# Two PSUM banks for the experts, one copy of the attention output a step, query spread and hats in smaller pieces, one transpose of the gates

### Which function is being tuned?

```python
# layer 0: deformable attention, 4 groups, 9 taps, on a group-normed image
qkv = conv2d(x @ w_qkv + b_qkv, w_dw, groups=3 * c)
for i in range(G):                     # dilation 1, 3, 5, 7
    off = conv1x1(pconv(q_img, pconv_off_w[i]), w_off[i], b_off[i])
    k_list.append(deform_sample(kv[0, :, i], off, mask, dil, dil * PAD))
    v_list.append(deform_sample(kv[1, :, i], off, mask, dil, dil * PAD))
attn = softmax(einsum('bgnc,bgckn->bgnk', qf, ks_))
x = x + einsum('bgnk,bgckn->bgnc', attn, vs_) @ w_proj + b_proj
# layer 1a: causal linear attention on layer-normed tokens
q, k = elu(q) + 1, elu(k) + 1
t = t + einsum('bti,btij->btj', q, cumsum(k v)) / (einsum('bti,bti->bt', q, cumsum(k)) + 1e-6)
# layer 1b: 8 experts, the best two by the router
top_p, top_i = top_k(softmax(ln(t) @ router_w + router_b), 2)
t = t + sum over the two of  top_p / sum(top_p) * (ln(t) @ expert_w[e] + expert_b[e])
```

### What does the change do?

- The experts' first halves stay in PZ and the second halves go to PY, so that each bank has one reader. The phases of the experts move from 28-35 to 30-37, and a turn ends with phase 48. The second layer norm's transpose and the router move from PY to PX. The first product of a turn into PY waits until the next turn's numerators have been read.
- The gates of four tiles are transposed in one matmul, and the experts' biases are added by one matmul with a block-diagonal `be_sb` (32 x 512) in place of four.
- The attention outputs of a step's eight units lie side by side in PO and are copied once a step.
- The query of the step after next is spread in four pieces over the last four units of a step, a step earlier than before; the load of the next band's query is issued a step earlier. The two operations on the hats stand in two units. The last chunk's copy stands ahead of the turns' work on ScalarE.

```diff
 SLOTS = SLOTS_A + UNITS * (STEPS + 2)
-FIRST_TURN, TURN, LAST_PHASE = SLOTS_A + 61, 16, 46
+FIRST_TURN, TURN, LAST_PHASE = SLOTS_A + 61, 16, 48
 TURNS = B * BANDS
...
-OWN = (3, 3, 2)
+OWN = (8,)
 OWN_AT = [(g_, sum(OWN[:g_]), k_) for g_, n_ in enumerate(OWN) for k_ in range(n_)]
...
-        be_sb = sb("be_sb", [E, C])
+        be_sb = sb("be_sb", [4 * E, 4 * C])
...
                   (s_row[:, 2 * C:], br.rearrange("(a n) -> a n", a=1))]
-        loads_after_zero = []
+        loads_after_zero = [(be_sb[E * j:E * j + E, 128 * j:128 * j + 128], be) for j in range(4)]
         for g in range(G):
...
                         sp.wait_ge(v_out, b * V_OUT + V_OUT)
-                    if t % 4 == 3 and 0 <= t and t + 1 < STEPS:
-                        load_qj((t + 1) // 4)
+                    if t % 4 == 2 and t + 2 < STEPS:
+                        load_qj((t + 2) // 4)
                     if 2 <= t < STEPS:
...
                         nc.gpsimd.tensor_tensor(lneg[k], lneg[k], lrs[k], ALU.mult).then_inc(std_ready[k], 1)
-                    if phase in (30, 32, 34, 36):
-                        j = (phase - 30) // 2
+                    if phase in (32, 34, 36, 38):
+                        j = (phase - 32) // 2
                         ch = Chain(pool, pool_c, U, CHAIN_P)
...
                         pe.wait_ge(ln_ready, U + 1)
+                        if U:
+                            pe.wait_ge(logit_ready, U)
                         turned(PX, ln, lnT_ready)
...
                         if done > 0:
-                            pe.wait_ge(ex_scaled, 4 * done)
                             pe.wait_ge(ex_used, 4 * done)
...
                         turned(PX, qk[:, 512:1024], kt_ready)
-                        if U:
-                            pe.wait_ge(logit_ready, U)
+                        done = U if u == 0 else U - 1
+                        if done > 0:
+                            pe.wait_ge(ex_scaled, 4 * done)
                         pe.wait_ge(at_free, b * MISC + 2 * min((u + 1) // 2 + 1, ROUNDS - 1))
...
                         pe.wait_ge(ln2_ready, U + 1)
-                        turned(PY, ln2, ln2T_ready)
+                        if u < BANDS - 1:
+                            pe.wait_ge(dve_c1, (U + 1) * CHAIN_C1 + 1)
+                        turned(PX, ln2, ln2T_ready)
                     if phase == 19:
...
                         for j in range(4):
-                            ins = mm(PY[:, E * j:E * j + E], q4(ln2T[U % 2], j), wr_sb[:, :], start=True, stop=True)
+                            ins = mm(PX[:, E * j:E * j + E], q4(ln2T[U % 2], j), wr_sb[:, :], start=True, stop=True)
                         ins.then_inc(route_ready, 1)
...
                         else:
-                            pe.wait_ge(ex_scaled, 4 * U)
                             pe.wait_ge(ex_used, 4 * U)
-                        for j in range(4):
-                            ins = mm(PZ[0:E, 128 * j:128 * j + 128], rw[:, E * j:E * j + E], ident[:, :], start=True, stop=True)
-                        ins.then_inc(gateT_ready, 1)
+                        mm(PZ[0:4 * E, 0:128], rw, ident[:, :], start=True, stop=True).then_inc(gateT_ready, 1)
                     if phase == 26:
                         pe.wait_ge(gateT_copied, U + 1)
-                        for j in range(4):
-                            ins = mm(q4(PZ, j), wT[:, 128 * j:128 * j + 128], be_sb[:, :], start=True, stop=True)
-                        ins.then_inc(bias_c, 1)
-                    if 28 <= phase < 36:
-                        k = phase - 28
-                        j, h = divmod(k, 2)
-                        if k == 0:
+                        mm(PZ[:, :], wT, be_sb[:, :], start=True, stop=True).then_inc(bias_c, 1)
+                    if 30 <= phase < 38:
+                        j, h = divmod(phase - 30, 2)
+                        if h:
+                            if j:
+                                pe.wait_ge(ex_scaled, 4 * U + j)
+                            elif u < BANDS - 1:
+                                pe.wait_ge(dve_c1, (U + 2) * CHAIN_C1)
+                        elif j:
+                            pe.wait_ge(ex_used, 4 * U + j)
+                        else:
                             pe.wait_ge(acc_ready, U + 1)
-                        elif h:
-                            pe.wait_ge(ex_used, 4 * U + j + 1)
-                        else:
-                            pe.wait_ge(ex_scaled, 4 * U + j)
-                        mm(PZ[:, :], q4(ln2T[U % 2], j), we_sb[:, 512 * h:512 * h + 512], start=True, stop=True).then_inc(ex_ready, 1)
+                        mm((PZ, PY)[h][:, :], q4(ln2T[U % 2], j), we_sb[:, 512 * h:512 * h + 512], start=True, stop=True).then_inc(ex_ready, 1)
...
                         pe.wait_ge(v_in[v % 2], (b * (STEPS // 2) + v // 2 + 1) * V_IN)
-                    at_unit = OWN_AT[n][2]
-                    if unit == ALL_UNITS - 1:
-                        pe.wait_ge(o_copied, b * (len(OWN) * STEPS) + groups_until(unit - 2))
+                    out = 128 + HC * OWN_AT[n][2]
                     pe.wait_ge(t_copied, b * (2 * ALL_UNITS) + 2 * unit + 2)
                     for k in range(CHUNKS):
-                        for h in range(STRIPS // PACK):
-                            at, p = HC * (4 * n + k) + VRUN * PACK * h, 32 * PACK * h
-                            out = 128 + 128 * at_unit + p
-                            ins = mm(PO[p:p + 32 * PACK, out:out + 32 * PACK],
-                                     keysT[unit % 2][0:KEYS, 128 * k + p:128 * k + p + 32 * PACK],
-                                     view(vt[v % 2][0:KEYS, at:at + 1], [[VRUN, PACK], [1, HC]]),
-                                     start=k == 0, stop=k == CHUNKS - 1)
+                        for j in range(STRIPS):
+                            at, p = VRUN * j + HC * (4 * n + k), PIX * j
+                            ins = mm(PO[p:p + PIX, out:out + HC], keysT[unit % 2][0:KEYS, 128 * k + p:128 * k + p + PIX],
+                                     vt[v % 2][0:KEYS, at:at + HC], start=k == 0, stop=k == CHUNKS - 1)
                     ins.then_inc(o_ready, 1)
...
                         dst = PY
-                        turns_before = b * BANDS + max(2 * a - 1, 0)
+                        turns_before = b * BANDS + max(2 * a - 2, 0)
                         if turns_before:
-                            pe.wait_ge(logit_ready, turns_before)
+                            pe.wait_ge(ex_scaled, 4 * turns_before)
                         if k:
...
                             score(h, n - (UNITS - AHEAD))
-                        if a is not None and n in (2, 3):
-                            attn_turn(a, n - 2)
+                        if a is not None and n in (3, 4):
+                            attn_turn(a, n - 3)
                         turns(slot_of(b, t, n))
...
                         act.wait_ge(ln2T_ready, U + 1)
-                        A(ln2T[U % 2], PY[:, :], ACT.Copy).then_inc(ln2T_copied, 1)
+                        A(ln2T[U % 2], PX[:, :], ACT.Copy).then_inc(ln2T_copied, 1)
                     if phase == 20:
...
                         act.wait_ge(gateT_ready, U + 1)
-                        A(wT, PZ[0:E, :], ACT.Copy).then_inc(gateT_copied, 1)
-                    if phase in (29, 31, 33, 35):
-                        j = (phase - 29) // 2
+                        A(wT, PZ[0:4 * E, 0:128], ACT.Copy).then_inc(gateT_copied, 1)
+                    if phase in (31, 33, 35, 37):
+                        j = (phase - 31) // 2
                         if j < 2:
...
                         for e in range(4):
-                            ins = A(q4(late_ex[j % 2], e), q4(PZ, e), ACT.Copy, scale=rw[:, E * j + 4 + e:E * j + 5 + e])
+                            ins = A(q4(late_ex[j % 2], e), q4(PY, e), ACT.Copy, scale=rw[:, E * j + 4 + e:E * j + 5 + e])
                         ins.then_inc(ex_scaled, 1)
...
                     A(hat[h % 3], hat[h % 3], ACT.Abs).then_inc(absd, 1)
+
+                def hats_done(h):
+
                     act.wait_ge(absd, b * STEPS + h + 1)
...
-                def spread_q(h):
+                def spread_q(h, j):
                     i, g = divmod(h, G)
-                    if g == 0:
+                    if g == 0 and j == 0:
                         act.wait_ge(qj_in, b * (64 * ROUNDS) + 64 * i + 64)
-                    if h >= 2:
+                    if h >= 2 and j == 0:
                         act.wait_ge(s_mm, b * ALL_UNITS + UNITS * (h - 1))
-                    for j in range(STRIPS):
-                        r = slice(32 * j, 32 * j + 32)
-                        ins = A(view(qbd[h % 2][r, PIX * j:PIX * j + 1], [[128, PATCHES], [PC, PR], [1, PC]]),
-                                view(qj[r, QROWS * g + 1:QROWS * g + 2], [[PC, PATCHES], [RP, PR], [1, PC]]),
-                                ACT.Copy, scale=SCALE)
-                    ins.then_inc(qbd_ready, 1)
```

(54 more changed lines are left out.)

### What does the profiler show before the change?

The page is one execution under the profiler, slowest core; times in us unless marked ns, Lnnn a source line. Parts: engine busy times, 40 slices in busy tenths (PEclk is TensorE's granted clock), DMA queues, the critical chain, the costliest instruction groups (busy, mean ns, idle before and its releaser), DMA issues.

```text
span 2746.2 us, 72459 instructions
## 1 busy us (share of the span) xinstructions
PE 2225.5 (81%) x29102; PEld 1445.1 (53%) x29102; DVE 2050.8 (75%) x4164; ACT 1374.8 (50%) x3531; POOL 1314.7 (48%) x1850
## 2 busy tenths in 40 slices
PE   6778888888978888887897888888888788888775
PEld 3446555554644555555464555555455455555542
DVE  4877687858887777785997777776788777877553
ACT  3136665654235756555323676565523476556532
POOL 0026656652225656563322765665222566565532
PEclk9979999998987999999997999999999899989986
DMA  3365444310344443340136354333024454432100
GB/s 101 104 147 141 133 115 106 112 48 12 115 117 102 134 125 103 92 127 26 47 103 139 90 152 112 86 91 103 20 61 130 106 150 124 121 86 75 59 16 8
DMA packets 202826, 263.49 MB, mean 96 GB/s; under 512 B 86488, under 2 KB 154350, under 8 KB 200942
## 3 DMA queue, kind: packets, MB, share of 16 engines
q1 hardware_dynamic: 200174, 250.36, 33.8%
q10 hardware_dynamic: 2304, 8.39, 0.8%
HBM read 193.81 MB, written 57.58 MB: 92 GB/s over the span
## 4 chain that ended last, share of the span: by engine, by line
PE 41%; DVE 27%; ACT 15%; issue 8%; SPq 4%; DMA 2%; POOL 1%; ACTq 1%; PEld 0%; DVEq 0%; PEldq 0%; POOLq 0%
DVE arena L1572 7%; PE P L770 6%; PE P L905 6%; PE P L938 5%; PE P L923 3%; DVE arena L1601 3%; PE P L833 3%; PE P L852 3%; ACT arena L1163 3%; DVE arena L1614 2%; ACT late L1035 2%; DVE late L1491 2%; ACT arena L1184 2%; PE P L686 2%; DMA late<-attn_dram 2%
## 5 line engine op out<-in xcount | busy, mean ns | idle before, releaser
L650 POOL TENSOR_TENSOR arena<-arena 128x270 f32<-128x270 f32 x1024 | 722.5, 738 | 429.4 <-PE P L905 299.4
L528 POOL TENSOR_TENSOR late<-late 128x128 f32<-128x128 f32 (+1 forms) x512 | 327.6, 651 | 736.2 <-ACT late L1035 715.8
L1163 ACT ACTIVATE arena<-P 108x512 f32<-108x512 f32 x512 | 305.6, 597 | 594.2 <-PE P L905 590.1
L1614 DVE TENSOR_TENSOR arena<-P,arena 128x540 f32<-128x540 f32 x512 | 362.0, 714 | 227.9 <-PE P L938 225.4
L938 PE MATMUL P<-arena,qbd 128*128 128x432 f32 (+3 forms) x1024 | 452.0, 529 | 57.1 <-ACT qbd L1128 35.6
L905 PE MATMUL P<-ident,arena 128*108 128x128 f32 x2560 | 411.5, 288 | 86.2 <-ACT arena L1163 44.3
L905 PEld LDWEIGHTS P<-ident,arena 128*108 128x108 f32 x2560 | 314.9, 139 | 244.9 <-issue 144.4
L770 PE MATMUL P<-we_sb,late 128*128 128x512 f32 x512 | 303.7, 677 | 153.0 <-DVE late L1491 89.9
L1572 DVE SCALAR_TENSOR_TENSOR arena<-arena,dw_sb 128x1024 f32<-128x1024 f32 (+1 forms) x320 | 367.9, 1210 | 0.9
L1601 DVE TENSOR_REDUCE arena<-arena 128x108 f32<-128x1080 f32 x256 | 325.5, 1271 | 2.2
L923 PE MATMUL P<-arena 108*32 108x32 f32 x20480 | 296.8, 203 | 1.9 <-issue 1.8
(11 more groups left out here) (163 smaller groups left out, 3145.8 us busy)
## 6 DMA issues: line engine op xcount, KB each, us to landing
arena<-vd_dram SPq DMA_DIRECT2D x384, 198.0 KB
arena<-vd_dram SPq DMA_DIRECT2D x384, 99.0 KB
arena<-kd_dram SPq DMA_DIRECT2D x64, 181.0 KB, 5.1
arena<-kd_dram SPq DMA_DIRECT2D x64, 145.0 KB, 4.4
qd_dram<-arena SPq DMA_DIRECT2D x4, 2178.0 KB, 8.3
arena<-qd_dram SPq DMA_DIRECT2D x64, 132.0 KB, 4.4
arena<-in_x_dram SPq DMA_DIRECT2D x16, 512.0 KB, 6.9
offs_dram<-arena SPq DMA_DIRECT2D x64, 128.0 KB, 2.4
```

The source lines that it names most:

```text
L528: add = lambda out, other: nc.gpsimd.tensor_tensor(out, out, other, ALU.add)
L650: ins = nc.gpsimd.tensor_tensor(view(att[unit % 3][:, TAPS * xp:TAPS * xp + 1], [[KEYS, CHUNKS], [1, TAPS], [2 * TAPS, WR]]), view(hat[v % ...
L1163: A(keysT[unit % 2][0:KEYS, 0:512], PT[0:KEYS, :], ACT.Copy).then_inc(t_copied, 1)
L1614: V.tensor_tensor(prod[n // 2 % 2][:, 540 * (n % 2):540 * (n % 2) + 540], view(P[unit % 3][:, 0:1], [[WC + 2 * d, 3 * WR], [d, 3], [1, WC] ...
```

### How long did it take before?

| what | value |
|---|---|
| profiled execution, its own time | 2747.75 us |
| its span | 2746.2 us |
| TensorE busy | 2225.5 us (81%) |
| VectorE busy | 2050.8 us (75%) |
| ScalarE busy | 1374.8 us (50%) |
| GpSimd busy | 1314.7 us (48%) |
| experts' matmuls (L770), 512 | 303.7 us busy, 153.0 us idle before them |
| ScalarE's output copies (L1184), 768 | 175.9 us busy |
| ScalarE's query spread (L1128), 256 | 114.2 us busy |

### What did the forecast say?

The prediction took TensorE's waits, in program order, to bound the kernel. Experts 100, query spread 35, output copies 15 and gates 20 made 170 us; 55 to 60%, 95 us, off 2754.5 gave 2660 us, range 2600 to 2715.

### Did it help?

Run time went down by 5.7%.

The changed kernel took 2598.2 us (median of 4 runs, 2592.0 to 2609.7) beside 2758.05 us for the kernel before in the same runs: a ratio of 0.9432, 95% interval 0.9387 to 0.9477.

The account below looks back on a forecast made before the run.

Parts of the forecast that it names:

- The bottleneck: Stage with all branches in flight: TensorE is the fullest engine, 165.8 us busy in 200, and each of its waits delays everything.
- the sum of 170 us: TensorE's time saved over the whole kernel by experts, query spread, output copies and gates: 170 us.
- Experts, 100 us: Expert matmuls: a bank for each reader removes most waits for VectorE (89.9 us) and ScalarE (47.9 us); 100 us off.
- The wait for the next turn's numerators: First expert product into the second bank waits for the next turn's VectorE chain: about 1 us for each of 32 turns.
- Copies, 15 us: Attention output copies: one instead of twelve a step takes 15 us of TensorE's 22.8 us wait.
- off the path: Output copies on ScalarE: it loses some 150 us of work, claimed not to count towards the kernel's time.
- Query spread, 35 us: Query spread, awaited 35.6 us by TensorE: pieces a step earlier take nearly all of that wait.
- Gates, 20 us: Gate transposes and biases, put at 35 us in all: one matmul in place of four saves about 20 us.
- 55 to 60% of the sum reaches the end: Whole kernel: of 170 us saved on TensorE, 95 us comes off the 2754.5 us total.
- the next limit: Stage with all branches in flight: VectorE, 81% busy, becomes the limit after TensorE, so not all savings reach the end.
- The other reason given: Whole kernel: some of the removed waits will reappear elsewhere, so not all savings reach the end; no separate size given.

### Why was the prediction right in direction and too small?

The prediction added up 170 us that TensorE would save (experts 100, query spread 35, output copies 15, gates 20), took 55 to 60% of the sum as what reaches the end, and forecast 2660 us; 2598.2 us were measured.

**Main cause.** TensorE's work of all branches stands in one sequence, and the change removes waits in it for the engines that read or feed TensorE. Its waits that ended with ScalarE fell from 260.6 to 159.1 us and those that ended with VectorE from 155.6 to 133.5 us; those that ended with a transfer rose from 58.5 to 94.8 us (sums of the rows of waits). Three parts of the change share the gain, and none is it alone: the copies of attention outputs gave 54 us when made alone in the kernel before (2703.9 us), the query spread and hats dealt out gave 59 us alone (2699.2 us), and the second bank of the experts is worth some 60 us, since the changed kernel with one bank took 2662.6 us. Everything but the second bank gave 98 us; copies and spread by themselves add up to 113, a difference within the intervals. Their waits do overlap: both relieve the same ScalarE queue, and of the 44.3 us that TensorE waited for copies of transposed weights the copies alone cut 19.6 and the spread and hats alone 40.6, more than the row holds.

**The bottleneck was right.** TensorE was named as the engine whose waits set the time. The Trainium skill, "Perfetto Trace Analysis", section "Optimization Strategies", says the same: when the matmul engine idles for others, optimize those. The trace agrees, with ScalarE only 50% busy and yet behind 260.6 of TensorE's 520.7 idle us.

**That the sum of 170 us came near the 156 that arrived is luck: its terms were off both ways.**

- *Experts, 100 us:* too high; some 60 arrived. The waits for readers did vanish (137.8 to 3.1 us), but the changed kernel with one bank shows 129 us more idle time before the experts and only 49 us more in all. What was freed was waited for again before the layer norms' transposes (22.0 us behind ScalarE with one bank, 67.3 with two). The wait for the next turn's numerators was estimated at 1 us for each of 32 turns; it measured 29.2 us in all, so that part was right. With two banks and the old waits the kernel took 2684.1 us, so it is the removed wait that pays, not the bank.
- *Copies, 15 us:* this step failed most. The prediction counted the one row that names the copy (22.8 us) and put ScalarE's 150 us of work "off the path". It was on it: with the work cut from 175.9 to 46.8 us and the copies from twelve to three a step, but TensorE's three waits a step kept, the kernel before came to 2701.6 us, 48 us less. Only 22.1 us of that came off the named row. Another 23.9 came off TensorE's wait for the copies of transposed weights (44.3 to 20.4 us), which stood behind the output copies in ScalarE's queue. That cost was in another row, under the name of the copy that came late and not of the one that made it late.
- *Query spread, 35 us:* the named row was right; the scoring matmuls' idle time fell by 27 us. The rest was not seen: spread and hats too stood ahead of the copies of transposed weights, and with both dealt out alone TensorE's wait for these fell from 44.3 to 3.7 us. With the spread only moved earlier, in one piece, the kernel before gains about 42 us; dealing it and the hats out gives some 20 more, a rough number.
- *Gates, 20 us:* the number was right by luck. The prediction took a stretch of five turns for ten and so put the two groups at 35 us in all, of which 20 would go. They took 78.0 us before (39.3 and 38.7) and 57.1 after (13.7 and 43.4), 20.9 less: the transposes lost 25.6 and the bias grew by 4.7. They were not tried alone.

**"55 to 60% of the sum reaches the end" failed.** The reason given was that VectorE, 81% busy in the full stage, would be the next limit. It was not: its work stayed at 2043 us (2050.8 before) and its two largest waits for TensorE fell from 343.2 to 149.2 us. VectorE's busy share said how full it was, but its waits said that it stood behind TensorE, so it moved up with it. It may still be close in places: from 600 to 800 us in the trace of the changed kernel VectorE was busy 175.5 of 200 us and TensorE 171.5. The other reason given, that some of the waits would reappear elsewhere, did hold, for the experts.

**What the sum left out.** TensorE's busy time fell by 67 us, and the gates' own 21 do not explain it. (The busy times of groups overlap, so they do not add up to the engine's.) Three groups whose matmuls did not change in number or size lost 46 us of busy time: transposes of weights 411.5 to 392.6, scoring 452.0 to 438.8, experts 303.7 to 289.5. The granted clock, 0.917 before and 0.919 after, is too little changed to explain this. With one bank the transposes (393.8) and the scoring (437.7) were as short, but the experts, whose waits were back, took 314.4. The mean of one transpose hardly moved (288 to 286 ns). That matmuls which follow each other without a wait overlap more fully is the likely reason; it was argued from these rows and not tried.

**Left open.** The gates, the later start of the experts' phases, and the last chunk's copy ahead of the turns' work on ScalarE, were not tried by themselves.

### What carries over to other kernels?

A row of waits names the instruction that came last, not the one that made it late: before an engine's work is called off the path, look at what stands behind it in its queue and who waits for that. Long blocks on a half-idle engine are worth shortening, splitting or moving if a small, often awaited operation shares the queue. And before an engine that is 75 to 80% busy is called the next limit, look whether its own waits are for the engine that is being relieved.

### What did the runs show of the hardware that was not expected?

ScalarE's copy of 32 partitions by 96 or 64 elements took 229 ns on the mean, that of 128 partitions by the same 96 or 64 elements 244 ns, and one of 128 by 256 elements 383 ns. Four copies of a quarter of the partitions cost nearly four times one copy of all, which is why the packed layout alone took the copies from 175.9 to 46.8 us. On TensorE, four bias matmuls of 8 rows and 128 columns and one of 32 rows and 512 columns cost about the same (38.7 and 43.4 us busy over 32 turns).
